# Self-attention's first image prepared within the last group of the convolution attention

**Trace summary.** One profiled execution on the slowest core, in us unless ns is written; L12 is line 12 of the kernel. 1 busy time (PEld: TensorE's weight loads), 2 busy tenths in 40 slices (PEclk: granted clock), 3 DMA queues, 4 the chain that ended last, 5 costly groups with the idle time before them and its releaser, 6 DMA issues. The chain is left out here.

```text
span 2216.8 us, 27539 instructions
## 1 busy us (share of the span) xinstructions
PE 2047.1 (92%) x10056; PEld 1392.6 (63%) x10056; DVE 1411.4 (64%) x2071; ACT 1283.2 (58%) x2209; POOL 250.7 (11%) x272
## 2 busy tenths in 40 slices
PE   5999999789999999999999837999999959999997
PEld 4788888544454444554544215777777748888886
DVE  6766774577777777777777124666666544565665
ACT  4344543227777767777777724666666645565654
POOL 2000000002221221112223000000000000000000
PEclk8999999569999999999999968999999979999999
DMA  3344555987776666777772034333333125543341
GB/s 113 91 120 151 198 173 193 200 178 103 110 118 114 101 115 102 123 109 109 109 120 95 10 98 128 90 107 99 102 103 93 41 84 191 199 167 145 133 148 52
DMA packets 144054, 268.08 MB, mean 121 GB/s; under 512 B 23472, under 2 KB 87728, under 8 KB 139952
## 3 DMA queue, kind: packets, MB, share of 16 engines
q1 hardware_dynamic: 134800, 240.44, 44.8%
q0 software_dynamic: 7680, 25.17, 3.5%
q10 hardware_dynamic: 1440, 0.71, 0.1%
HBM read 156.37 MB, written 107.24 MB: 119 GB/s over the span
## 5 line engine op out<-in xcount | busy, mean ns | idle before, releaser
L791 DVE TENSOR_REDUCE a_nmax<-a_sm 128x1 f32<-128x1024 f32 x512 | 603.2, 1220 | 186.3 <-PE a_sm L811 186.3
L1046 ACT ACTIVATE p_shared<-a_st 128x512 f32<-128x512 f32 x1024 | 556.8, 597 | 236.7 <-PE a_st L1071 235.2
L1086 PE MATMUL a_pv<-p_shared,a_va 128*32 128x512 f32 x2048 | 272.5, 604 | 0.9 <-ACT p_shared L1046 0.9
L1071 PE MATMUL a_st<-a_qf,a_kf 121*128 121x512 f32 x704 | 254.2, 439 | 10.8 <-ACT p_shared L1046 8.0
L1071 PEld LDWEIGHTS a_st<-a_qf,a_kf 121*128 121x128 f32 x704 | 119.2, 189 | 208.3 <-ACT p_shared L1046 197.6
L811 PE MATMUL a_sm<-a_kf,a_qf 120*128 120x512 f32 x704 | 218.1, 431 | 16.6 <-DMA a_kf<-kq_d 13.0
L1845 DVE SCALAR_TENSOR_TENSOR x_h_lo<-x_hid,x_wts,x_h_hi 128x512 fp32r<-128x512 f32 x128 | 96.1, 751 | 139.8 <-ACT x_h_hi L1806 139.7
L1935 PE MATMUL x_h_ps<-x_v_hi,x_w 128*128 128x512 f32 x512 | 183.4, 400 | 0.0
L1949 PE MATMUL x_y_ps<-x_h_hi,x_w 128*128 128x512 f32 x512 | 180.7, 394 | 0.0
L811 PEld LDWEIGHTS a_sm<-a_kf,a_qf 120*128 120x128 f32 x704 | 135.2, 202 | 68.6 <-DVE a_nmax L791 23.9
L1802 ACT ACTIVATE x_hid<-x_h_ps,x_bias 128x512 f32<-128x512 f32 x128 | 88.1, 688 | 140.2 <-PE x_h_ps L1935 140.2
(11 more groups left out here) (262 smaller groups left out, 3399.8 us busy)
## 6 DMA issues: line engine op xcount, KB each, us to landing
x_w<-w_d SPq DMA_DIRECT2D x31, 1024.0 KB, 8.2
rel_d<-p_shared SPq DMA_DIRECT2D x14, 2048.0 KB, 11.5
a_qf<-rel_d SPq DMA_DIRECT2D x22, 512.0 KB
a_qf<-rel_d SPq DMA_DIRECT2D x44, 256.0 KB
c_xtok<-in_x SPq DMA_DIRECT2D x8, 1024.0 KB, 6.5
va_d<-c_va SPq DMA_DIRECT2D x16, 512.0 KB, 7.0
a_va<-va_d SPq DMA_DIRECT2D x32, 256.0 KB, 23.6
a_w_st<-in_L_ffn_W POOLq DMA_DIRECT2D x32, 256.0 KB, 5.0
```

The costliest lines, as they stand in the source:

```text
L791: nc.vector.tensor_reduce(nmax[:, h, t:t + 1], sm[k % 2][:], axis=AX.X, op=ALU.max, negate=True).then_inc(sm_read, 1)
L1046: nc.scalar.activation(probs[:, t % 2, h, half * HALF:(half + 1) * HALF], st[half][:], ACT.Exp).then_inc(exp_done, 1)
L1071: nc.tensor.matmul(st[half][:], kf[j][0:ROW_M + 1, h, t * P:(t + 1) * P], qf[j][0:ROW_M + 1, h, 2 * t // TT, half * HALF:(half + 1) * HALF ...
L1086: m = nc.tensor.matmul(pv[32 * h:32 * h + 32, cols], va[j][:, t, h, :], probs[:, t % 2, h, cols], start=t == 0, stop=t == TT - 1, skip_gro ...
```

**Old kernel.**

| What | Value |
|---|---|
| median of 3 runs | 2222.51 us (2220.38 to 2223.59) |
| the profiled execution's own time, and its span | 2218.53 us, 2216.8 us |
| busy: PE, DVE, ACT, POOL | 92%, 64%, 58%, 11% of the span |
| last group of the convolution attention, first to last scores | about 1230.0 to 1279.2 us |
| first DMA issue of the self-attention's block | 1285.78 us |
| first matmul of its scores | 1349.62 us |
| four transposes of a mix or turn step at full clock | 0.66 us |
| granted clock, 1290 to 1300, 1300 to 1320, 1320 to 1340 us | 0.50, 0.67, 0.71 |

**Computes.**

```python
# x: (8, 32, 32, 256)
x = x + conv_attn(_gn(x), ...)     # layer 0: 192 channels of a 3x3 convolution, beside 64 channels of
                                   # attention (8 heads of 8, relative positions), projected by attn_w
t = _to_tokens(x)                  # (8, 1024, 256)
t = t + attn(_ln_t(t), W_q, W_k, W_v, W_o, b_o)      # layer 1: softmax(Q K^T / sqrt(128)) V W_o + b_o + inputs
t = t + ffn(_ln_t(t), Wr, br, W1, b1, W2, b2, gamma, beta)   # 2 of 8 experts for each image
return t.reshape(x.shape)
```

**Change tried.** FRONT is gone from the self-attention's block. A new class holds its buffers, semaphores and steps. The steps on TensorE come one or two at a time behind each pair of score steps of the last group (numbers 0 to 15), and two more (16 and 17) around the last weighted sums. What ScalarE did in FRONT is on VectorE here, and the multiplication by the inverted sums is on GpSimd. The loads are issued in the last group but one, ahead of the transfers of the last group's maxima. Image 0's sums are loaded and inverted in groups 3 to 5, and those of images 1 to 6 in the last group, between two steps of image 0; those of image 7 follow in the self-attention. Buffers lie where those of groups already finished were. The wait for the last store of the convolution attention has moved from the end of its block to the load of image 7's sums. Image 0's step vt(1) too is in the last group.

```diff
@@ -971,8 +972,22 @@
                         load(n + 2, (j + 2) % BUFS)
                     if not (isinstance(n, int) and n == 0):
                         store(n - 1)
+                    if n == 3:
+                        sp.wait_ge(out_stored, 16 * 3)
+                        first.load_sums(sp, 0)
+                    if n == 5:
+                        first.store_sums(sp, 0, 1)
+                    if n == NG - 2:
+                        sp.wait_ge(st_done, (NG - 2) * NS)
+                        first.load(sp)
                     if more:
                         maxima(sp, n + 1, (j + 1) % BUFS, ahead)
+                    if n == NG - 1:
+                        sp.wait_ge(out_stored, 16 * (NG - 1))
+                        for b in range(1, B - 1):
+                            first.load_sums(sp, b)
+                        sp.wait_ge(st_done, (NG - 1) * NS)
+                        first.load_next(sp)
                     if n < E:
                         turn_biases(n)
 
...
+                for m in (2 * NG - 2, 2 * NG - 1):
+                    load_weights(m)
+                    split_weights(m)
+                first.pool(pool)
                 pool.wait_ge(w_stored, 32 * 4 * E)
 
             @block.scalar
@@ -1057,8 +1079,11 @@
                 def period(n, j, more, ahead):
                     if more:
                         first_pass_maxima(dve, n + 1, ahead)
+                    if n == 4:
+                        first.invert_sums(dve, 0, 1)
 
                 all_groups(dve, period)
+                first.vector(dve, st_done, (NG - 1) * NS, a_ps, b_ps)
...
+                        else:
+                            if s == 0:
+                                pe.wait_ge(sm_read, maxima_read)
+                            first.tensor(pe, s // 2, a_ps, b_ps)
 
                 pe.sem_inc(exp_done, 2)
                 pe.sem_inc(pv_done, 4)
                 pe.sem_inc(out_ready, 2)
                 all_groups(pe, period)
+                first.tensor(pe, STEPS // 2, a_ps, b_ps)
                 for half in range(2):
                     weighted(NG - 1, (NG - 1) % BUFS, TT - 1, half)
-
...
+class FirstImage:
...
+    def load(self, sp):
+        sp.wait_ge(self.sums_stored, 16)
+        for j in range(2):
+            self.load_weighted(sp, 0, j)
+        self.load_mix(sp, 0, False)
+        for j in range(2):
+            self.load_x(sp, 0, j)
+        sp.wait_ge(self.consts, 3)
+        for g in range(GROUPS):
+            for h in range(HG):
+                sp.dma_start(self.wp[32 * h:32 * h + DH, g], self.attn_w[(g * HG + h) * DH:(g * HG + h + 1) * DH]).then_inc(self.proj_loaded, 16)
+        sp.dma_start(self.pb[DK:P], self.attn_b.rearrange("(p a) -> p a", a=1)).then_inc(self.proj_loaded, 16)
+        for i, w in enumerate(self.w_qkv):
+            sp.dma_start(self.w_st[:, :, i], w.rearrange("(k p) u -> p k u", p=P)).then_inc(self.w_loaded, 16)
+        sp.dma_start(self.wo[:], self.w_o).then_inc(self.w_loaded, 16)
+        sp.dma_start(self.bo[:], self.b_o.rearrange("(a c) -> a c", a=1).to_broadcast([P, C])).then_inc(self.w_loaded, 16)
+
+    def load_next(self, sp):
+        for j in range(2):
+            sp.wait_ge(self.x_loaded[j], 16)
+            self.load_x(sp, 1, j)
+        self.store_sums(sp, 1, B - 2)
+        sp.wait_ge(self.sums_stored, 32)
+        for j in range(2):
+            self.load_att(sp, 1, j)
+        self.load_mix(sp, 1)
...
+    def pool(self, pool):
+        for k in range(2):
+            pool.wait_ge(self.att_loaded[k], 16 * (1 + GROUPS))
+            self.nc.gpsimd.tensor_tensor(self.att[k][:], self.att[k][:], self.rsb[k][:], ALU.mult).then_inc(self.norm_ready, 1)
+        for k in range(2):
+            pool.wait_ge(self.var_ready, k + 1)
+            self.nc.gpsimd.tensor_tensor(self.rstd[:, k], self.var[:, k], self.power[:], ALU.pow).then_inc(self.rstd_ready, 1)
...
+    def vector(self, dve, scores_done, last_group, a_ps, b_ps):
+        nc = self.nc
+
+        def split_weights():
+            dve.wait_ge(self.w_loaded, 16 * 5)
+            nc.vector.tensor_copy(self.w_hi[:], self.w_st[:])
+            dve.drain()
+            nc.vector.tensor_tensor(self.w_lo[:], self.w_st[:], bits(self.w_hi[:]), ALU.subtract).then_inc(self.w_split, 1)
+
+        def project(k):
+            dve.wait_ge(self.b_done, b_at("proj", k) + 1)
+            nc.vector.tensor_scalar(self.mixT[DK:P, 1, half(k)], b_ps[DK:P, :], self.pb[DK:P], None, ALU.add).then_inc(self.b_read, 1)
+
+        def mix(k):
+            dve.wait_ge(self.a_done, a_at("mix", k) + 1)
+            dve.wait_ge(self.x_loaded[k // 2], 16)
+            nc.vector.tensor_tensor(self.xb[0][:, pair(k), :], by_tile(a_ps), self.xb[0][:, pair(k), :], ALU.add).then_inc(self.a_read, 1)
+
+        def variance(k):
+            self.spread(dve, self.xb[0][:, k * QT:(k + 1) * QT, :], self.st6, self.mv, self.var[:, k], self.var_ready)
+
+        def apply(k):
+            dve.wait_ge(self.rstd_ready, k + 1)
+            nc.vector.tensor_scalar(self.grow[0][:, k], self.rstd[:, k], 1.0, None, ALU.add)
+            nc.vector.scalar_tensor_tensor(self.shift[0][:, k], self.mv[:, :, 0], -1.0, self.rstd[:, k], ALU.mult, ALU.mult
+                                           ).then_inc(self.shift_ready, 1)
+            dve.wait_ge(self.shift_ready, k + 1)
+            if k == 0:
+                dve.wait_ge(scores_done, last_group)
+            else:
+                dve.wait_ge(self.a_done, a_at("ut", 1) + 1)
+            for i in range(QT):
+                last = nc.vector.tensor_scalar(self.u[:, i, :], self.xb[0][:, k * QT + i, :], self.rstd[:, k, i:i + 1],
+                                               self.shift[0][:, k, i:i + 1], ALU.mult, ALU.add)
+            last.then_inc(self.u_ready, 1)
+
+        def turned(k):
+            dve.wait_ge(self.a_done, a_at("ut", k) + 1)
+            hi, lo = self.uT_hi[:, :, cols(k)], self.uT_lo[:, :, cols(k)]
+            nc.vector.tensor_copy(hi, by_chunk(a_ps)).then_inc(self.uhi_ready, 1)
+            dve.wait_ge(self.uhi_ready, k + 1)
+            nc.vector.tensor_tensor(lo, by_chunk(a_ps), bits(hi), ALU.subtract).then_inc(self.a_read, 1)
+
+        def query_key(what, k):
+            dve.wait_ge(self.b_done, b_at(what, k) + 1)
+            hi, lo = (buf[:, half(k)] for buf in ((self.q_hi0, self.q_lo0) if what == "q" else (self.k_hi0, self.k_lo0)))
+            scale = SCALE if what == "q" else 1.0
+            nc.vector.tensor_scalar(hi, b_ps, scale, None, ALU.mult).then_inc(self.bhi_ready, 1)
+            dve.wait_ge(self.bhi_ready, HI_STEPS.index((what, k)) + 1)
+            nc.vector.scalar_tensor_tensor(lo, b_ps, scale, bits(hi), ALU.mult, ALU.subtract).then_inc(self.b_read, 1)
+
+        def values(k):
+            dve.wait_ge(self.a_done, a_at("v", k) + 1)
+            nc.vector.tensor_copy(self.vT32[:], a_ps).then_inc(self.a_read, 1)
+
+        def values_turned(k):
+            dve.wait_ge(self.a_done, a_at("vt", k) + 1)
+            nc.vector.tensor_copy(self.v0[:, k * QT:(k + 1) * QT, :], a_ps.rearrange("p (t u) -> p t u", u=U)).then_inc(self.a_read, 1)
+
+        split_weights()
+        project(0)
+        mix(0)
+        project(1)
+        mix(1)
+        variance(0)
+        mix(2)
+        apply(0)
+        mix(3)
+        variance(1)
+        turned(0)
+        turned(1)
+        apply(1)
+        self.invert_sums(dve, 1, B - 2)
+        query_key("q", 0)
+        query_key("k", 0)
+        values(0)
+        values_turned(0)
+        turned(2)
+        turned(3)
+        query_key("q", 1)
+        query_key("k", 1)
+        values(1)
+        values_turned(1)
+
+    def tensor(self, pe, i, a_ps, b_ps):
+        nc = self.nc
+
+        def project(k, g):
+            if k == g == 0:
+                pe.sem_inc(self.a_read, 1)
+                pe.sem_inc(self.b_read, 1)
+                pe.wait_ge(self.proj_loaded, 16 * (NH + 1))
+            if g == 0:
+                pe.wait_ge(self.norm_ready, k + 1)
+                pe.wait_ge(self.b_read, b_at("proj", k) + 1)
+            m = nc.tensor.matmul(b_ps[DK:P, :], self.wp[:, g, :], self.att[k][:, g, :], start=g == 0, stop=g == GROUPS - 1)
+            if g == GROUPS - 1:
+                m.then_inc(self.b_done, 1)
+
+        def mix(k):
+            pe.wait_ge(self.a_read, a_at("mix", k) + 1)
+            if k == 0:
+                pe.wait_ge(self.mix_loaded, 32)
+                pe.wait_ge(self.consts, 2)
+            pe.wait_ge(self.b_read, b_at("proj", k // 2) + 2)
+            for t in range(2):
+                for c in range(KC):
+                    m = nc.tensor.transpose(by_tile(a_ps)[:, t, tile(c)], self.mixT[:, c, tile(2 * k + t)], self.ident[:])
+            m.then_inc(self.a_done, 1)
+
+        def turn(k):
+            pe.wait_ge(self.a_read, a_at("ut", k) + 1)
+            pe.wait_ge(self.u_ready, k // 2 + 1)
+            for t in range(2):
+                for c in range(KC):
```

(199 more changed lines are left out.)

147 lines of the change are left out of this document (99 added, 48 removed).

**Outcome.** Change in run time: -2.8%.

The time after the change is 2157.75 us (median of 4 runs, 2157.41 to 2159.53) against 2221.45 us before (median of 4, 2217.82 to 2223.59). The ratio is 0.9716, 95% interval 0.97 to 0.9733: faster by 63.7 us.

What follows compares the result with a forecast made beforehand. The last group was taken as bound by its chain of scores, exponentials and weighted sums, with room. The terms 66.9 - 5 - 2.5 = 59.4 us less gave 2163 us, range 2155 to 2172.

Steps and rivals of the forecast that it cites:

- 66.9 us taken off the path: Between the convolution attention's last copy and the self-attention's first scores: uncovered loads and small steps, 66.9 us, leave the path entirely.
- 5 us given back in the last group: In the last group: steps too long for the free time and a stall lengthen it by about 5 us.
- 2.5 us left at the boundary: At the block's boundary: it stays, an estimated 2 to 3 us without its wait for the store.
- room in the last group: In the last group: its chain of scores, exponentials and weighted sums has room, a step up to about 1.1 us free.
- two windows: Profile windows: a group with a first pass runs 13 exponentials in 10 us, the last group 14.
- half a projection: On TensorE in the last group: takes 0.95 us, within the free step of up to about 1.1 us.
- the two pairs with half a projection and transposes: In the last group: two steps hold a half projection and four transposes, 0.5 us over, 1 us in all.
- the first queries', the first values' and the second queries' products: In the last group's loop: a product of six takes at most 1.66 us, some 0.4 us over.
- the wait behind the inversion of the sums: On VectorE: inverting 384 sums a partition, about 2.5 us, precedes reading the queries; an estimated 2 us of stall.
- the sixth product: At the end of the last group's loop: some 0.4 us over like the other five, 2 to 3 us together.
- The way in which it could have been slower: On TensorE: steps awaiting VectorE hold up exponentials; 44 us exposed and a halved clock give about 2250 us; slower: 0.02.

**Why the prediction was right.**

The forecast was 2163 us (2155 to 2172), built as 66.9 us taken off the path, 5 us given back in the last group and 2.5 us left at the boundary. It came out at 2157.75 us. The direction, the cause and the range held; three terms were mis-sized and one was missing. The priced terms together came to 59.1 us in the traces (65.13 less 6.02) against the forecast's 59.4. That they agree so closely is in part luck, since a wait priced 1.1 us too high and a product priced 1.0 us too low cancel.

- **The main cause: a chain that stood bare now lies under other work.** Between the last copy of the convolution attention and the first scores of the self-attention lay 66.85 us, in which TensorE did nothing but the first image's small steps, after first waiting 24.0 us for their loads and the two blocks' boundary. After the change it is 1.72 us. The two halves of this were separated. With the loads early but all steps behind the last group, the kernel took 2196.74 us, and the steps alone 47.6 us. So laying them between the score steps is worth 39.0 us, with what the lower clock costs the bare chain. The other 24.7 us come with the early loads, the moved wait for the last store and the other engines, together; these three were not taken apart.
- **There was room in the last group, as forecast.** The forecast drew it from two windows: the exponentials ran as fast in a group that had four more matmuls for every two steps. The trace after shows it: with transposes alone (0.6 us) a pair of score steps kept its 3.10 us. It was a little smaller than forecast, where a step of up to 1.1 us was taken as free: half a projection, recorded with 1.07 us, lengthened the pair by 0.22 us. The Trainium skill says in "Perfetto Trace Analysis", section "Optimization Strategy", that where the busiest engine changes over time, "performance may be improved by interleaving those regimes"; the 39.0 us agree. The Trainium skill, in "Perfetto Trace Analysis", section "Identifying the Most-Contended Engine", warns that the busy share of matmuls isn't a good measure of how near TensorE is to its peak, and points to the share of the peak arithmetic reached and to the busy share of the weight loads. Here the matmuls' 8.64 of 10 us looked nearly full, the weight loads had 2.65, and most of the room was there.
- **The growth of the group: forecast 5 us, measured 6.0 (52.75 to 58.77).** The forecast's own parts add up to 5 to 6 us. What each cost: a half of a projection by itself, forecast as free, 0.22 us, twice; the two pairs with half a projection and transposes 0.6 us each (forecast 0.5); the first queries', the first values' and the second queries' products 0.42 us each (forecast 0.4). The first keys' product cost 1.35 us, of which 0.93 was the wait behind the inversion of the sums, forecast as 2 us: with the inversion moved behind the first values, that pair fell from 4.45 to 3.52 us and no other changed. The step that failed is the sixth product, reckoned like the others at 0.4 us. It stands behind the fifth and ahead of the last weighted sums, and the last pair grew from 2.67 to 4.45 us, 1.78 for the two. If the fifth cost 0.42 like the three before it, the sixth cost an estimated 1.36, nearly the whole time for which it held TensorE (1.5 us, from its first matmul at 1287.41 to the weighted sums at 1288.90): almost nothing hid it.
- **The boundary: forecast 2 to 3 us, measured 1.72.** The next block's scores begin 1.07 us after VectorE's last copy. What the wait for the last store would have cost here was not measured by itself.
- **Missing in the sum: 4.2 us less after the first scores, in step with the clock.** Of TensorE's work in this stretch only image 0's last four transposes (0.66 us) had left it, yet it went from 867.18 to 862.99 us. Of the 4.2 us, 1.9 lie in the first image and 1.7 in the last. The table has the first image's length (from its first maximum to the next image's) and the granted clock over just that time, in the five traces:

  | Kernel | first image, us | granted clock |
  |---|---|---|
  | before | 57.67 | 0.91 |
  | the change, with all steps behind the last group | 55.88 | 0.94 |
  | the change | 55.73 | 0.94 |
  | the change, with its loads issued in the last group | 54.73 | 0.97 |
  | the change, with the sums inverted after the first values | 53.84 | 1.00 |

  The last four do the same work there, and differ by 2.0 us, in the order of the clock. The last image's scores took 37.85 us before at a granted clock of 0.95, and 36.13 to 36.16 at 1.00 in the four others. The clock's level there differs between traces of the same work, so part of the 4.2 us is chance: there is one trace of the kernel before. No run held the clock fixed, so that it made these differences is argued: the lengths times the share missing from 1.00 give an estimated 5.2 us lost in the first image before and 3.3 in the change, 1.9 apart, as measured. The start of the last group, too, lies anywhere from 1229.25 to 1232.72 us in the five traces. The convolution attention's first exponentials already begin at 475.67 to 478.34 us, so nearly all of this comes from the convolutions, which the change leaves alone.
- **The way in which it could have been slower is real.** The forecast named it: TensorE waits in order, so a step whose input is missing holds up the exponentials. With the loads issued at the start of the last group instead of in the one before, the first step waited 21.80 us, ScalarE 23.16 us, and the kernel took 2179.61 us. In the change as made, the loads were there, and the one time that a step waited for its input inside the group was 0.71 us in the profile.

**What to carry to other kernels.**

Where two stages meet and the second begins with a serial chain of small steps, look at the last round of the first stage: it may lack the look-ahead work of the other rounds, and what that work took for free is the room for the chain. Give each slot no more than the work it has lost, put little ahead of the stage's closing step, and let every input be there beforehand, since an engine that waits in order passes a single missing load on in full. Look at the order on the engine that takes over work as well: an independent long instruction ahead of a short one that others wait for is a wait of its own.

**What was not expected of the hardware.**

- With all steps behind the group, the bare chain ran for more than half of its time at TensorE's lower level of 1.2 GHz (granted clock 0.71 on the mean from the last copy to the first scores), although TensorE had been at full clock until it began: granted 1.00 in 1280 to 1290 us, 0.71 in the next ten, 0.50 in the ten after, with TensorE busy 7.60, 2.48 and 6.00 us of ten. The mean came back to 0.84 and fell again to 0.58. The chain cost 47.6 us where 36 had been reckoned before that run; how much of that is the clock, and how much is VectorE making both parts of each result in turn, was not separated. The Trainium skill says in "TensorE: Matmul & The Clock Gate", section "What's actually happening", that the throttled state is the default and activity releases it. The traces agree: with the same steps between the scores the clock stayed at 1.00 to the end of the group.
- Half a projection and a first pass's four matmuls are recorded alike (1.07 and 1.09 us), yet the first lengthened a pair of score steps by 0.22 us and the second by nothing. The lengths hide a part of it: with the first pass's matmuls the pair's next scores start 1.49 us after the ones ahead of them (1210.22 to 1211.71 in the trace before), with half a projection 1.67 us (1234.64 to 1236.31 after). So the starts tell that TensorE is held 0.18 us longer, and the recorded lengths do not. Why it is held longer was not tried.
